# Transposes by TensorE in place of transposing transfers, copied out of PSUM by VectorE in layer one and ScalarE in layer two

**Trace summary.** One profiled execution on the slowest core, in us unless ns is written; L12 is line 12 of the kernel. 1 busy time (PEld: TensorE's weight loads), 2 busy tenths in 40 slices (PEclk: granted clock), 3 DMA queues, 4 the chain that ended last, 5 costly groups with the idle time before them and its releaser, 6 DMA issues.

```text
span 2041.1 us, 34615 instructions; the slowest of 8 cores (2027.5 to 2041.1 us)
## 1 busy us (share of the span) xinstructions
PE 1897.9 (93%) x11426; PEld 1114.8 (55%) x11426; DVE 1212.6 (59%) x1881; ACT 682.2 (33%) x1534; POOL 483.2 (24%) x915
## 2 busy tenths in 40 slices
PE   2549999989999999999999799999999999999998
PEld 1437666756677666766667344444444444444443
DVE  3225545557777777777773645655555565555563
ACT  2104555532222222222222423444333344433342
POOL 2001211133444444444430211110111111111110
PEclk9879999989999999999999999999999999999999
DMA  9965777674445444454432943334433334443322
GB/s 199 172 109 135 194 174 185 166 168 118 110 117 150 124 127 111 118 149 128 125 99 69 261 104 74 74 87 94 93 93 83 73 78 93 93 93 93 75 68 65
DMA packets 301617, 242.12 MB, mean 119 GB/s; under 512 B 238848, under 2 KB 252160, under 8 KB 300032
## 3 DMA queue, kind: packets, MB, share of 16 engines
q1 hardware_dynamic: 266816, 146.83, 30.1%
q0 software_dynamic: 16192, 59.52, 12.3%
q10 hardware_dynamic: 18432, 33.56, 6.1%
HBM read 149.43 MB, written 50.33 MB: 98 GB/s over the span
## 4 chain that ended last, share of the span: by engine, by line
PE 59%; DMA 14%; DVE 8%; issue 6%; POOL 6%; SPq 3%; ACT 2%; another core or an unknown queue 2%; DVEq 0%; ACTq 0%; POOLq 0%
PE psO L829 21%; PE psG L814 15%; PE psG L728 12%; PE psBU L814 5%; DMA UT<-R 2%; DMA TQ<-f1T 2%; PE psO L741 2%; DMA f1h<-TO 2%; DMA w<-w13T 2%; PE psBU L689 2%; PE psO L701 1%; DMA f2h<-TO 1%; DVE SM L934 1%; DVE X L925 1%
## 5 line engine op out<-in xcount | busy, mean ns | idle before, releaser
L728 PE MATMUL psG<-ZT,w 128*128 128x256 bf16 x5376 | 615.7, 275 | 27.7 <-DVE GV L917 21.1
L728 PEld LDWEIGHTS psG<-ZT,w 128*128 128x128 bf16 x5376 | 524.0, 99 | 118.2 <-issue 48.0
L829 PE MATMUL psO<-f2q,HQT 128*128 128x512 fp8e4 x2048 | 451.4, 381 | 9.1 <-DMA HQT<-HQ 9.1
L814 PE MATMUL psG<-f1q,XQT 128*128 128x512 fp8e4 x1536 | 344.0, 380 | 6.0 <-DVE PRE L1066 5.8
L829 PEld LDWEIGHTS psO<-f2q,HQT 128*128 128x128 bf16 x2048 | 201.4, 98 | 254.1 <-issue 15.5
L662 ACT ACTIVATE H<-PRE 128x512 f16<-128x512 f32 x256 | 160.9, 629 | 483.9 <-DVE PRE L1066 482.3
L741 PE MATMUL psO<-w2sb,GV 128*128 128x512 bf16 (+1 forms) x1320 | 298.3, 380 | 0.0
L917 DVE TENSOR_TENSOR GV<-GS,psG 128x256 bf16<-128x256 bf16 x352 | 146.1, 416 | 228.7 <-ACT GS L592 225.0
L592 ACT ACTIVATE GS<-psG 128x256 bf16<-128x256 f32 x352 | 132.8, 380 | 433.4 <-PE psG L728 425.7
L814 PEld LDWEIGHTS psG<-f1q,XQT 128*128 128x128 bf16 x1536 | 150.2, 98 | 189.4 <-issue 10.4
L741 PEld LDWEIGHTS psO<-w2sb,GV 128*128 128x128 bf16 (+1 forms) x1320 | 125.3, 98 | 170.2 <-issue 35.6
(11 more groups left out here) (87 smaller groups left out, 1445.9 us busy)
## 6 DMA issues: line engine op xcount, KB each, us to landing
X<-x SPq DMA_DIRECT2D x32, 512.0 KB, 4.9
TQ<-f1T ACTq DMA_DIRECT2D x64, 256.0 KB, 4.0
xoh<-X SPq DMA_DIRECT2D x32, 512.0 KB, 4.9
TQ<-f2T ACTq DMA_DIRECT2D x64, 256.0 KB, 4.1
TQ<-f1T POOLq DMA_DIRECT2D x64, 256.0 KB, 3.7
TQ<-f2T POOLq DMA_DIRECT2D x64, 256.0 KB, 3.5
XO<-xoh SPq DMA_DIRECT2D x32, 512.0 KB, 3.3
out<-XO SPq DMA_DIRECT2D x32, 512.0 KB, 3.2
```

The source lines that it names most:

```text
L728: mm = e.matmul(psG[n % 3][0:fsz, k * TT:(k + 1) * TT], w13[:, at:at + fsz], ZT[:, c, :], start=(c == 0), stop=(c == NC - 1))
L814: mm = e.matmul(PS6[n % 4][:], XQT[i % 3][:, c, :], f1q[:, c, g * 512:(g + 1) * 512], start=(c == 0), stop=(c == NC - 1))
L829: mm = e.matmul(psO[i % 2][:, h * 512:(h + 1) * 512], HQT[i % 2][:, fc, :], f2q[:, fc, h * 512:(h + 1) * 512], start=(fc == 0), stop=(fc = ...
```

**Timings so far.**

| what | value |
|---|---|
| median of three runs | 2046.53 us (2044.01 to 2048.99) |
| profiled execution, its own time | 2042.63 us |
| its span, slowest core | 2041.1 us (cores from 2027.5) |
| TensorE busy | 1897.9 us, 93% |
| VectorE busy | 1212.6 us, 59% |
| ScalarE busy | 682.2 us, 33% |
| GpSimd busy | 483.2 us, 24% |
| mean DMA rate | 119 GB/s |

**Computes.**

```python
# layer one, on x = layernorm(x)
u = rmsnorm(x, ssm_norm_w)
Bu = einsum('btd,nd->btn', u, B_w)
h_t = sigmoid(log_lambda) * h_{t-1} + Bu_t          # scan over 4096 rows
y = einsum('btn,dn->btd', hs, C_w) + D_skip * u
x = x + y
z = rmsnorm(x, ffn_norm_w)
ffn = einsum('btf,df->btd', silu(z @ w1.T) * (z @ w3.T), w2)   # 1024 -> 2736 -> 1024
return x + ffn                                       # added to the layer's input

# layer two, on x = layernorm(x)
def bitlinear(x, w, b):
    xq = act_quant(rmsnorm(x))                       # per row, 127 / max|x|
    wq = weight_quant(w)                             # by mean|w|, to -1, 0, 1
    return einsum('bsd,fd->bsf', xq, wq) + b
h = gelu(bitlinear(x, w1, b1))                       # 1024 -> 4096
return bitlinear(h, w2, b2)                          # 4096 -> 1024, added to the layer's input
```

**Modification.** The transposing transfers are gone. TensorE transposes 128x128 pieces against an identity (`turn`), eight into one PSUM bank seen as bf16, and an engine copies the 1024 columns of a bank to SBUF: VectorE for u and z of layer one (ScalarE for some of tiles 0 to 2), ScalarE for the activations (`copy_x`) and hidden rows (`copy_h`) of layer two. The quantized activations come back from HBM by a plain load (`load_xr`). In PSUM layer one turns into the banks of `psG` and `psO`; in layer two `psO[0]` takes the turned pieces, so `psO[1]` alone takes the output of `dn`. `HQT` has one buffer in place of two, and `XQT` two in place of three. In layer one the first tiles have an order of their own: tile 1's inputs are prepared between the slices of tile 0, and tile 1's slices run ahead of and between the parts of tile 0's `down`. The rounding of layer two's weights comes one tile later (measured in tiles 2 to 5, rounded in tiles 6 to 15), and the threshold is worked out during tile 6's first slices.

```diff
+    inG = [psG[b][:].bitcast(BF16) for b in range(2)]
+    inO = [psO[b][:, 0:512].bitcast(BF16) for b in range(2)]
+
+    PST = [psO[0][:, h * 512:(h + 1) * 512].bitcast(BF16) for h in range(2)]
+    PS7 = [psO[1][:, h * 512:(h + 1) * 512] for h in range(2)]
...
+    TURN_X = {(i, 2 if i == 1 else 5): i + 1 for i in range(NB - 1)}
+    TURN_H = {(i, g): g for i in range(2, NB) for g in range(4)}
+    TURN_H.update({(1, 4 + g): g for g in range(4)})
...
-        def turn_u(t, b):
-            q.wait_ge(a_u, 2 * t + b + 1)
-            q.wait_ge(p_bu, t)
-            e.dma_start_transpose(out=UT[:, :, b * 128:(b + 1) * 128], in_=R[b][:]).then_inc(d_ut, 16)
-
-        def turn_z(t, b):
-            q.wait_ge(v_z, 2 * t + b + 1)
-            q.wait_ge(p_val, NG * t)
-            e.dma_start_transpose(out=ZT[:, :, b * 128:(b + 1) * 128],
-                                  in_=R[b][:]).then_inc(d_zt, 16)
...
-        def turn_hq(i):
-            q.wait_ge(v_hq, i + 1)
-            if i >= 2:
-                q.wait_ge(p_m7, 2 * (i - 1))
-            e.dma_start_transpose(out=HQT[i % 2][:], in_=HQ[:]).then_inc(d_hqt, 16)
...
+        def copy_u(t, b):
+            q.wait_ge(p_tu, 2 * t + b + 1)
+            q.wait_ge(p_bu, t)
+            e.activation(out=UT[:, :, b * 128:(b + 1) * 128], in_=chunks(turned_u(t, b)),
+                         func=AF.Copy).then_inc(a_ut, 1)
+
+        def copy_z(t, b):
+            q.wait_ge(p_tz, 2 * t + b + 1)
+            q.wait_ge(p_val, NF * t)
+            e.activation(out=ZT[:, :, b * 128:(b + 1) * 128], in_=chunks(turned_z(t, b)),
+                         func=AF.Copy).then_inc(a_zt, 1)
...
+        def copy_h(i, k):
+            q.wait_ge(p_th2, 4 * i + k + 1)
+            e.activation(out=HQT[:, 8 * k:8 * (k + 1), :], in_=chunks(PST[k % 2]),
+                         func=AF.Copy).then_inc(a_ht, 1)
+
+        def copy_x(i):
+            q.wait_ge(p_tx, i + 1)
+            if i >= 2:
+                q.wait_ge(p_m6, 8 * (i - 1))
+            e.activation(out=XQT[i % 2][:], in_=chunks(PST[0]), func=AF.Copy).then_inc(a_xt, 1)
+
+        copy_x(0)
         for i in range(NB):
             for g in range(8):
                 n = 8 * i + g
@@ -668,6 +735,12 @@
                     q.wait_ge(v_rd, 2 * i)
                 e.activation(out=SQJ[:], in_=H[i % 2][:, g * 512:(g + 1) * 512], func=AF.Square,
                              accum_out=MS8[:, g:g + 1]).then_inc(a_hsq, 1)
+                if (i, g) in TURN_H:
+                    copy_h(i - 1, TURN_H[i, g])
+                if (i, g) in TURN_X:
+                    copy_x(i + 1)
...
+        def turn(dst, src, done):
+            for c in range(NC):
+                mm = e.transpose(dst[:, c * 128:(c + 1) * 128], src[:, c * 128:(c + 1) * 128],
+                                 IDB[:])
+            mm.then_inc(done, 1)
+
+        def turn_u(t, b):
+            q.wait_ge(a_u, 2 * t + b + 1)
+            if t == 1:
+                q.wait_ge(v_w3, b + 1)
+            elif t == 2:
+                q.wait_ge(v_gv, 2 * NF)
+            elif t:
+                q.wait_ge(v_ev, 2 * (t - 2) + b + 1)
+            turn(turned_u(t, b), R[b], p_tu)
+
+        def turn_z(t, b):
+            q.wait_ge(v_z, 2 * t + b + 1)
+            if t < 2:
+                q.wait_ge(v_ut, 2 * t + b + 1)
+            elif t == 2:
+                q.wait_ge(a_ut, b + 1)
+            else:
+                q.wait_ge(v_gv, NF * t)
+            turn(turned_z(t, b), R[b], p_tz)
...
+        def turn_x(i):
+            q.wait_ge(d_xr[i % 3], 16 * (i // 3 + 1))
+            if i == 0:
+                q.wait_ge(v_ev, 2 * NT - 1)
+            else:
+                q.wait_ge(a_xt, i)
+            if i >= 3:
+                q.wait_ge(a_ht, 4 * (i - 1))
+            turn(PST[0], XR[i % 3], p_tx)
...
+        for fs in range(NF):
+            gate_val(0, fs)
+            if fs in (1, 2):
+                turn_u(1, fs - 1)
+            if fs == 4:
+                bu(1)
+            if fs in (7, 8):
+                y(1, fs - 7)
+            if fs in (12, 13):
+                turn_z(1, fs - 12)
+
+        for g, d in (((0, 6), (0, 6)), ((6, 9), (6, 12)), ((9, 12), (12, 17)), ((12, 15), (17, 22))):
+            for fs in range(*g):
+                gate_val(1, fs)
+            for fs in range(*d):
+                down_0(fs)
+        for fs in range(15, NF):
+            gate_val(1, fs)
+        down(1, 0, 0)
+        for b in range(2):
+            turn_u(2, b)
+        down(1, 0, 1)
+        bu(2)
+        down(1, 1, 0)
+        for b in range(2):
+            y(2, b)
+        down(1, 1, 1)
+        for b in range(2):
+            turn_z(2, b)
+        for t in range(2, NT):
             last = t + 1 == NT
             for fs in range(NF):
                 gate_val(t, fs)
+                if t == P2_FIRST and fs == 1:
+
+                    q.wait_ge(v_th, 2)
+                    q.wait_ge(v_sc, 3 * (t + 1) - 1)
+                    e.matmul(psBU[:, 0:2], ONES[:, 0:128], SUM2[:], start=True,
+                             stop=True).then_inc(p_th, 1)
+                if not last and fs == 10:
+                    turn_u(t + 1, 0)
+                if not last and fs == 13:
+                    turn_u(t + 1, 1)
                 if not last and fs == 15:
                     bu(t + 1)
                 if not last and fs in (18, 19):
                     y(t + 1, fs - 18)
+            for h in range(2):
+                down(t, 0, h)
+            if not last:
                 for b in range(2):
+                    turn_z(t + 1, b)
+            down(t, 1, 0)
+            if last:
+                turn_x(0)
+            down(t, 1, 1)
...
+                if (i, g) in TURN_H:
+                    turn_h(i - 1, TURN_H[i, g])
+                if (i, g) in TURN_X:
+                    turn_x(i + 1)
+
+        def turn_h(i, k):
+            q.wait_ge(v_hq, i + 1)
+            if k < 2:
+                q.wait_ge(a_xt, min(i + 2, NB) if i else 3)
+            if 4 * i + k >= 2:
+                q.wait_ge(a_ht, 4 * i + k - 1)
+            turn(PST[k % 2], HQ[:, k * 1024:(k + 1) * 1024], p_th2)
...
         def dn(i):
-            if i < 2:
-                q.wait_ge(v_ev, 2 * (NT - 1) + i + 1)
+            if i == 0:
+                q.wait_ge(v_ev, 2 * NT)
             else:
-                q.wait_ge(v_fin, 2 * (i - 1))
-            q.wait_ge(d_hqt, 16 * (i + 1))
+                q.wait_ge(v_fin, 2 * i)
+            q.wait_ge(a_ht, 4 * (i + 1))
             for h in range(2):
                 for fc in range(F2 // 128):
                     if i == 0 and fc % 8 == 0:
                         q.wait_ge(d_f2[fc // 8], 16)
-                    mm = e.matmul(psO[i % 2][:, h * 512:(h + 1) * 512], HQT[i % 2][:, fc, :],
-                                  f2q[:, fc, h * 512:(h + 1) * 512],
+                    mm = e.matmul(PS7[h], HQT[:, fc, :], f2q[:, fc, h * 512:(h + 1) * 512],
                                   start=(fc == 0), stop=(fc == F2 // 128 - 1))
                 mm.then_inc(p_m7, 1)
...
             if i + 1 < NB:
                 up(i + 1)
+            else:
+                for k in range(4):
+                    turn_h(i, k)
             dn(i)
...
+        def copy_u(t, b):
+            q.wait_ge(p_tu, 2 * t + b + 1)
+            if t:
+                q.wait_ge(p_bu, t)
+            e.tensor_copy(out=UT[:, :, b * 128:(b + 1) * 128],
+                          in_=chunks(turned_u(t, b))).then_inc(v_ut, 1)
+
+        def copy_z(t, b=1):
+            q.wait_ge(p_tz, 2 * t + b + 1)
+            q.wait_ge(p_val, NF * t)
+            e.tensor_copy(out=ZT[:, :, b * 128:(b + 1) * 128],
+                          in_=chunks(turned_z(t, b))).then_inc(v_zt, 1)
```

More of the change, by code:

```diff
@@ L154, in build @@
     ONES = TQ[0]
+    BWS = w2sb[:, 0:4, :].rearrange("p c n -> p (c n)").bitcast(F32).rearrange(
+        "p (c n) -> p c n", c=NC)
+    GV1 = [TQ[fs // 4][:].bitcast(BF16)[:, (fs % 4) * TT:(fs % 4 + 1) * TT] for fs in range(16)]
     SUMS = TO[0][:].bitcast(F32)
-    IDB = TM[:].bitcast(BF16)[:, 0:128]
     s1.close()
@@ L163, in build @@
     B2T = sbA(s2, "B2T", [128, D], F32)
-    XQT = [sbA(s2, "XQT%d" % i, [128, NC, 128], BF16) for i in range(3)]
+    XR = [sbA(s2, "XR%d" % i, [128, D], BF16) for i in range(3)]
+    XQT = [sbA(s2, "XQT%d" % i, [128, NC, 128], BF16) for i in range(2)]
     PRE = [sbA(s2, "PRE%d" % i, [128, 512], F32) for i in range(3)]
@@ L175, in build @@
     H = [sbA(s2, "H%d" % i, [128, F2], FP16) for i in range(2)]
-    HQT = [sbA(s2, "HQT%d" % i, [128, F2 // 128, 128], BF16) for i in range(2)]
+    HQT = sbA(s2, "HQT", [128, F2 // 128, 128], BF16)
     XO = [sbA(s2, "XO%d" % i, [128, D], F32) for i in range(3)]
     s2.close()
-    p_tu, p_tz, v_ut, a_zt = [sem(k) for k in ("p_tu", "p_tz", "v_ut", "a_zt")]
+    p_tu, p_tz, v_ut, a_ut, a_zt, v_zt = [sem(k) for k in
+                                          ("p_tu", "p_tz", "v_ut", "a_ut", "a_zt", "v_zt")]
```

(256 more changed lines are left out.)

89 lines of the change are left out of this document (43 added, 46 removed).

**Outcome.** New time over old: 1.0419, so slower.

The changed kernel takes 2133.52 us against 2047.76 us before (the median with a fourth run): 1.0419 of the time, 95% interval 1.0397 to 1.044. The forecast was 2121 us, 2085 to 2160. Executions in which the cores of a die were granted a lower clock are left out of all ratios.

The account below looks back on a forecast made before the run. TensorE was taken as layer two's limit, with ScalarE's copies a second price. The terms 74 + 28 + 32 − 39 − 7 + 1 = +89 us, some 14 off for small savings, gave 2121 us, range 2085 to 2160.

Parts of the forecast that it names:

- The transposes on TensorE: Layer two: 1,280 transposes added to a full TensorE, at 0.058 us each, cost 74 us.
- ScalarE's copies: Layer two: copies out of PSUM lengthen ScalarE's 512-column group to 2.5 us, costing about 1 us per block, 32 us.
- The stall: Layer two: the turn of the next activations waits for the fourth copy, about 1 us per block, 32 us.
- The chain from the last GELU to the quantized rows: Layer two: hidden rows quantized at 1517.3, next block's first group ending at 1523.5, so the chain stays hidden.
- Layer one: About 480 transposes cost 28 us, against 39 us back at the start, 7 us for the threshold and some 14 saved.
- small savings: Layer one: small savings may take some 14 us off the sum.
- The credit at the start: Start of layer one: 45 us back from UT's transfers, less 6 for the exposed turn into tile two.
- The threshold's wait: Layer one: TensorE's wait of 7.2 us for the threshold becomes hidden, counted as 7 us back.
- The change of layers: Between layers and at the end: HQT's 9.1 us go, exposed copies and four turns cost about 10, net +1 us.

**Why the prediction was right, and where its terms were not.**

The main cause of the measured 1.0419 is that layer two, full on TensorE before (495.00 of 495.00 us busy in a stretch), was given 40 transposes per block, and that ScalarE's copies of the transposed rows out of PSUM make a second limit of about the same height. A block went from 27.63 to 30.18 us, 76.9 us over the layer. With layer two alone put back to the transfers the kernel took 0.9993 of the time before, blocks of 27.63 us again.

1. The transposes on TensorE: foreseen at 0.058 us each, 74 us in layer two. Measured: 0.056 us in the stream at a granted clock of 1.00, the higher of the two levels. With seven eighths of the hidden rows' copies left out a block took 29.86 us, 2.23 us above the old one, 71 us over 32 blocks. This step held. The Trainium skill's page "TensorE: Matmul & The Clock Gate", section "Back-to-back issue gap", gives about 81 ns for a 128-column matmul with its weight load in a real kernel, and about 56 ns for the isolated one. Each transpose here had its weight load, and this trace agrees with the second figure.
2. ScalarE's copies: foreseen as a stall of 1 us per block, 32 us, on top of the transposes. The mechanism held (the turn, that is the transposing, of the next activations waits for the fourth copy), the size did not: the copy was counted with its whole duration of 1.02 us, but held ScalarE for 0.91 us to its next instruction, so ScalarE's groups of 512 columns stand 2.30 us apart in place of the 2.5 us estimated, against 2.17 us of TensorE's. The block grew by 0.32 us over TensorE's own limit, some 10 us in all.
3. The stall was rightly worked out as what ScalarE's group has over TensorE's. What a sum of the two terms does not show is that they are limits side by side: the second is a price only on top of the first, and removing the first alone gives nothing back. With 28 of the 40 transposes left out a block still took 30.19 us, for TensorE then waited for the copies; with seven eighths of the hidden rows' copies left out alone 29.86 us; with both left out 28.30 us. Taking these transposes away returned nothing, though they are where TensorE's added time is seen.
4. The chain from the last GELU to the quantized rows was said to stay hidden. It did: in the changed kernel no turn in the steady blocks waits for the quantized rows.
5. Layer one was to end 32 us earlier: 39 us at the start (45 less 6), 7 us for the wait on the threshold of the weight rounding and 14 us of small savings, less 28 us for its transposes. Its last gate came 17.0 us earlier; in the other executions of the changed layer one it came 4 to 8 us later than in this one, so the gain is some 9 to 17 us. The credit at the start was too large by about 10 us: by the medians of the eight cores tile 2's gates began at 202.6 in place of 231.1 us, 28.5 us earlier (with 64 transposes, 3.6 us at 0.056 us each, already paid). The wait of 40.5 us for the transposed rows of the state-space block (UT) is gone as said, but TensorE now waits 10.0 us for the normalized rows of tile 2, in the midst of tile 1's down product, and more there in small pieces. From there to the last gate the changed kernel took 11.7 us longer. The threshold's wait of 7.2 us is gone; which other terms of that stretch were off was not separated.
6. The change of layers was taken as even: about 10 us for the copy of the first activations, which stands behind the last centring of layer one's rows on ScalarE, and for the end, against 9.1 us of waits for the hidden rows' transfers. It cost 29.6 us. The step that failed is that the later rounding of the weights was read only for the threshold's wait: it puts seven roundings between the last gate and the addition of the first output, VectorE waits 17.4 us in five pieces there for their stores, and TensorE waits 15.0 us for the addition. With the last tile's roundings spread over its slices that stretch fell from 89.8 to 72.0 us (60.2 before the change) and the ratio to 1.0361. With the roundings left together and layer two's transfers put back it was 73.2 us.

So the time fell into the range with three stretches off: layer one 15 us dearer than the sum had it, the change of layers 29 us dearer, and layer two's blocks 29 us cheaper (76.9 us against 74 for the transposes and 32 for the stall). That the total came out within 13 us of the forecast is in part luck, for these errors partly cancelled; the largest term, the transposes, was read from rows and held.

**What to carry to other kernels.**

Where TensorE was full, each transpose moved to it cost its 0.056 us in the stream, and what came back were only waits that the trace had shown: the transfers of layer two cost TensorE 9.1 us of waits in all, and their replacement 76.9 us in the blocks. Before adding up two engines' new work as two prices, lay their group times side by side: 2.17 us on TensorE and 2.30 us on ScalarE for the same group are one limit with the other close behind it. Leaving out seven eighths of the hidden rows' transposes alone returned nothing, and of their copies alone 0.32 of 2.55 us per block. Where a change shifts other work by a tile, look at what that work now stands in front of.

**What the hardware showed beyond that.**

A transpose's own duration in the trace is 0.22 us, four times the 0.056 us that it costs in a row of them. The Trainium skill's page "TensorE: Matmul & The Clock Gate", section "Part 4: PE-mode transpose", gives about 275 ns in a kernel. This is nearer to the duration here, 0.22 us, than to the 0.056 us in the stream. The copy of 1024 bf16 columns out of PSUM took ScalarE 1.00 us, and of 128 columns, in the run with one eighth of the copies, 0.26 us:

```profile
1513.37 0.26 ACT L714 ACTIVATE HQT<-psO 128x128 bf16<-128x128 bf16 x1
```
